# Low-rank FFN products in two steps, norms without an epsilon instruction, and a new order of a decoder's work on eight cores

## The diff under test

- Low-rank FFN: `rank_product` and `uv_copy` go. A new stage `rank` multiplies a group by U1, tiled four times over the columns, so that its 32 results stand in each of four blocks of 32 partitions; ScalarE copies them out; the four hidden products use 32 rows each, at their own place in the array. U1 and V1 come with the late weights, not in a load of their own.
- Norms: `guard` goes. The statistics get a third triple (0, 0, EPS * D) that GpSimd sets once, and the aggregate takes it in.
- Denominators are computed on VectorE, not ScalarE; reciprocals and ratios are taken by sequence, and the output product waits by sequence.
- The DMA that places the ones is issued by ScalarE's queue.
- All five order lists and the banks are new.

```diff
     "tensor": """
-        keys.0@0 values.0@1 taps_sum@2 spectra.0@3 taps_spectrum@2 turn0.0@0 spectra.1@4 turn0.1@2 any_rows@5
-        turn0.2@6 gates.0@0 spectra.2@3 inverse.0@2 pen_turn@4 gates.1@0 mixes.0@6 inverse.1@3 inverse.2@6
...
+        keys.0@0 keys.1@1 taps_sum@2 taps_spectrum@3 any_rows@2 spectra.0@0 turn0.0@3 spectra.1@4 turn0.1@5
+        spectra.2@6 turn0.2@0 inverse.0@7 spectra.3@2 gates.0@7 mixes.0@5 inverse.1@6 inverse.2@0 finals.0@6
...
     "sync": """
-        load_x.0 load_x.1 load_x.2 load_states load_x.3 load_keys load_mask load_early load_first load_split
-        load_rows load_ranks load_gu_high load_gu_low load_ctx place_ones store_keys.00 load_late store_keys.01
...
+        load_ctx load_states load_x.0 load_x.1 load_split load_keys load_mask load_x.2 load_x.3 load_first
+        load_rows load_early load_gu_high load_late store_keys.00 store_keys.01 store_keys.02 load_gu_low
...
-LATE = [(n, P) for n in ("woT", "aWT", "xWqT", "xWkT", "xWvT", "xWoT", "dist", "V2")]
+LATE = [(n, P) for n in ("woT", "aWT", "xWqT", "xWkT", "xWvT", "xWoT", "dist", "U1", "V1", "V2")]
...
     def stats(self, dve, g, x, ready):
         dve.eng.wait_ge(*ready)
         for b in range(GB):
-            last = dve.eng.bn_stats(self.st[:, g, b, :], x[:, b, :])
+            last = dve.eng.bn_stats(self.st[:, g, b, 0:6], x[:, b, :])
         dve.mark(last, self.name, "stats", g)
 
-    def moments(self, dve, g):
+    def moments(self, dve, g, guards=None):
         dve.eng.wait_ge(*dve.done(self.name, "stats", g))
+        if guards is not None:
+            dve.eng.wait_ge(*guards)
         for b in range(GB):
             last = dve.eng.bn_aggr(self.mv[:, g, b, :], self.st[:, g, b, :])
-        dve.mark(last, self.name, "variance", g)
-
-    def guard(self, dve, g):
-        dve.eng.wait_ge(*dve.done(self.name, "variance", g))
-        dve.mark(dve.eng.tensor_scalar(self.ve[:, g, :], self.mv[:, g, :, 1], EPS, None, ALU.add),
-                 self.name, "moments", g)
+        dve.mark(last, self.name, "moments", g)
 
     def rstd(self, pool, g, dve):
         pool.wait_ge(*dve.done(self.name, "moments", g))
-        pool.tensor_tensor(self.rs[:, g, :], self.ve[:, g, :], self.half[:], ALU.pow).then_inc(self.rstd_ready, 1)
+        pool.tensor_tensor(self.rs[:, g, :], self.mv[:, g, :, 1], self.half[:], ALU.pow).then_inc(self.rstd_ready, 1)
 
...
-    norm_room = [sb("n_st", [P, G, GB, 6]), sb("n_mv", [P, G, GB, 2])]
-    norm_room += [sb("n_" + n, [P, G, GB]) for n in ("ve", "rs", "nb")] + [half]
+    norm_room = [sb("n_st", [P, G, GB, 9]), sb("n_mv", [P, G, GB, 2])]
+    norm_room += [sb("n_" + n, [P, G, GB]) for n in ("rs", "nb")] + [half]
...
-            def rank_product():
-                out = banks.take(pe, "uv", 0, (uv_ready, 1))
-                pe.wait_ge(late_loaded, 32)
-                pe.matmul(out[:, 0:FC * P], ranks[:, 0:P], ranks[:, P:(1 + FC) * P], start=True,
-                          stop=True).then_inc(uv_made, 1)
+            def rank(g):
+                by_feature("rank", g, (rank_ready, g + 1), xT2_ready, w["U1"], xT[:, g])
 
             turn2 = transpose("turn2", n2, lambda g: xn[:, g], xT2_ready)
 
             def ffn_hidden(g):
                 outs = [banks.take(pe, ("h", f), g, (h_ready, FC * g + f + 1)) for f in range(FC)]
-                if g == 0:
-                    pe.wait_ge(uv_ready, 1)
-                pe.wait_ge(xT2_ready, g + 1)
+                pe.wait_ge(rank_ready, g + 1)
                 for f, out in enumerate(outs):
-                    pe.matmul(out[:, 0:W], uv[:, f * P:(f + 1) * P], xT[:, g], start=True, stop=True).then_inc(h_made, 1)
+                    at = slice(f * RANK, (f + 1) * RANK)
+                    pe.matmul(out[:, 0:W], w["V1"][at, :], one[at, g], start=True, stop=True,
+                              tile_position=(f * RANK, 0)).then_inc(h_made, 1)
 
...
-                out = banks.take(pe, "num", g, (aT_ready, g + 1))
+                out = banks.take(pe, "num", g, (aT_ready, GB * (g + 1)))
...
-                pe.wait_ge(aT_ready, g + 1)
-                for b in range(GB):
+                for b in range(GB):
+                    pe.wait_ge(aT_ready, GB * g + b + 1)
                     last = pe.matmul(out[:, b * P:(b + 1) * P], wide[:, g, 3, b * P:(b + 1) * P], w["xWoT"],
                                      start=False, stop=(b == GB - 1))
...
             def moments(norm):
-                return lambda g: norm.moments(own, g)
-
-            def guard(norm):
-                return lambda g: norm.guard(own, g)
+                return lambda g: norm.moments(own, g, (half_set, 4) if norm is n0 and g == 0 else None)
 
...
-            def reciprocals(g):
-                dve.wait_ge(den_ready, g + 1)
-                own.mark(dve.reciprocal(wide[:, g, 2], wide[:, g, 1]), "reciprocals", g)
-
-            def ratios(g):
-                dve.wait_ge(*own.done("reciprocals", g))
+            def denominators(g):
+                dve.wait_ge(lq_ready, g + 1)
+                dve.wait_ge(sum_ready, g + 1)
+                for b in range(GB):
+                    cols = slice(b * P, (b + 1) * P)
+                    last = dve.tensor_scalar(wide[:, g, 1, cols], wide[:, g, 0, cols], kv[:, g, b, D:D + 1], 1e-6,
+                                             ALU.mult, ALU.add)
+                own.mark(last, "denominators", g)
+
+            def reciprocals(g, b):
+                cols = slice(b * P, (b + 1) * P)
+                dve.wait_ge(*own.done("denominators", g))
+                own.mark(dve.reciprocal(wide[:, g, 2, cols], wide[:, g, 1, cols]), "reciprocals", g, b)
+
+            def ratios(g, b):
+                cols = slice(b * P, (b + 1) * P)
+                dve.wait_ge(*own.done("reciprocals", g, b))
                 dve.wait_ge(num_made, g + 1)
-                dve.tensor_tensor(wide[:, g, 3], bank("num", g), wide[:, g, 2], ALU.mult).then_inc(aT_ready, 1)
-
+                dve.tensor_tensor(wide[:, g, 3, cols], banks.of["num", g][:, cols], wide[:, g, 2, cols],
+                                  ALU.mult).then_inc(aT_ready, 1)
...
-            def uv_copy():
-                act.wait_ge(uv_made, 1)
-                act.copy(uv[:], bank("uv", 0, FC * P)).then_inc(uv_ready, 1)
+            def place_ones():
+                act.wait_ge(ones_ready, 1)
+                act.dma_start(k6[PR:NR].rearrange("p g s j w -> p (g s) (j w)"),
+                             heads_ones[:].rearrange("p j w -> p (j w)").unsqueeze(1).broadcast_to(
+                                 [4, G * PAIRS, 2 * W])).then_inc(ones_placed, 16)
...
-            def denominators(g):
-                act.wait_ge(lq_ready, g + 1)
-                act.wait_ge(sum_ready, g + 1)
-                for b in range(GB):
-                    cols = slice(b * P, (b + 1) * P)
-                    last = act.activation(wide[:, g, 1, cols], wide[:, g, 0, cols], ACT.Identity, bias=small[:, 0:1],
-                                          scale=kv[:, g, b, D:D + 1])
-                last.then_inc(den_ready, 1)
 
...
+                "rank": copies(columns, "rank", rank_ready, lambda g: one[:, g]), "place_ones": place_ones, "ffn_gelu": ffn_gelu,
...
-                pool.memset(small[:], 1e-6).then_inc(half_set, 1)
+                pool.memset(norm_room[0][:, :, :, 6:8], 0.0).then_inc(half_set, 1)
+                pool.memset(norm_room[0][:, :, :, 8], EPS * D).then_inc(half_set, 1)
...
+        "U1": np.tile(i["L0_ffn_U1"], (1, FC)),
+        "V1": i["L0_ffn_V1"].reshape(RANK, FC, P).transpose(1, 0, 2).reshape(P, P),
```

More of the change, by code:

```diff
@@ L68 @@
[L68 to L92, removed]
@@ new lines @@
+        spectra.2@6 turn0.2@0 inverse.0@7 spectra.3@2 gates.0@7 mixes.0@5 inverse.1@6 inverse.2@0 finals.0@6
+        gates.1@2 mixes.1@0 gates.2@6 mixes.2@2 turn0.3@0 finals.1@6 inverse.3@2 finals.2@6 turn1.0@0 mixes.3@5
+        queries.0@0 gates.3@6 values.0@2 values.1@0 turn1.1@7 turn1.2@3 pen_turn@4 queries.1@7 queries.2@3
+        kv_rows.0@7 kv_rows.1@6 kv_rows.2@5 finals.3@4 kv_rows.3@3 peaks.000@4 peaks.001@0 values.2@2
+        peaks.002@1 peaks.003@7 peaks.010@0 kv_sums.0@4 peaks.011@1 values.3@7 turn1.3@6 peaks.012@0 peaks.013@1
@@ new lines @@
+        turn_shifts.2@7 peaks.313@1 scores.101@4 turn_on.00@6 turn_on.01@2 scores.102@7 scores.103@3
+        scores.110@6 scores.111@2 project.0@7 scores.112@3 weigh.10@1 scores.113@3 scores.200@2 scores.201@1
+        scores.202@3 scores.203@7 turn_shifts.3@2 weigh.11@6 scores.210@2 scores.211@7 turn2.0@6 scores.212@3
+        scores.213@2 turn_raw.10@7 rank.0@6 weigh.20@3 ffn_hidden.0@6271 turn_raw.11@0 weigh.21@5 turn_on.10@2
+        scores.300@0 lows.0@3 turn_on.11@2 scores.301@1 scores.302@5 project.1@2 ffn_out.0@3 turn_raw.20@7
@@ new lines @@
+        turn_raw.21@2 scores.303@6 scores.310@0 scores.311@1 scores.312@5 scores.313@7 weigh.30@2 turn_on.20@5
+        turn_on.21@1 turn2.1@0 weigh.31@7 turn3.0@5 project.2@1 turn_raw.30@2 features.0@5 turn_raw.31@7
```

(55 more changed lines are left out.)

173 lines of the change are left out of this document (66 added, 107 removed).

## The program it belongs to

```python
def _L0_ffn_ref(x, U1, V1, b1, U2, V2, b2):        # 128 -> 32 -> 512 -> 32 -> 128
    P = jnp.einsum('bsd,dr->bsr', x, U1)
    H = jax.nn.gelu(jnp.einsum('bsr,rf->bsf', P, V1) + b1)
    Q = jnp.einsum('bsf,fr->bsr', H, U2)
    return jnp.einsum('bsr,rd->bsd', Q, V2) + b2
...
def _L1_xattn_ref(audio, video, Wq, ...):
    Q, K = jax.nn.elu(Q) + 1.0, jax.nn.elu(K) + 1.0
    KV = jnp.einsum('btd,bte->bde', K, V)
    K_sum = K.sum(axis=1)
    attn_num = jnp.einsum('btd,bde->bte', Q, KV)
    attn_denom = Q * K_sum[:, None, :] + EPS_DENOM
    attn_out = (attn_num / attn_denom) @ Wo.T + bo
    return _layernorm(audio + attn_out, gamma, beta)
...
x = x + _L0_attn_ref(_layernorm(x), ...)      # FFT convolution with gates
x = x + _L0_xattn_ref(_layernorm(x), ...)     # softmax attention on 120 context rows, 16 heads
x = x + _L0_ffn_ref(_layernorm(x), ...)       # low-rank FFN
x = x + _L1_attn_ref(_layernorm(x), ...)      # self attention with a distance bias
x = x + _L1_xattn_ref(_layernorm(x), ...)     # linear attention
x = x + _L1_ffn_ref(_layernorm(x), ...)       # gated FFN, FP4 blocks of 16
```

## The kernel as it stood

| | |
|---|---|
| device time, median of 3 runs | 181.19 us (179.95 to 181.54) |
| profiled execution | 180.61 us, span 178.7 us on its slowest core |
| spans of the eight cores | 172.5 to 178.7 us |
| granted TensorE clock, mean of core 3 (the slowest) | 0.933 |
| TensorE matmul busy | 142.8 us (80%) x1072 |
| VectorE busy | 126.3 us (71%) x418 |
| ScalarE busy | 124.3 us (70%) x314 |
| GpSimd busy | 78.7 us (44%) x124 |
| chain that ended last, by engine | PE 55%, ACT 13%, DVE 12%, DMA 9%, issue 4%, POOL 4% |
| ScalarE copy of a 128x256 tile out of PSUM (L1222) | 373 ns |
| product of the ranks (L704) | 1.1 us |
| one of the 16 GELUs of the low-rank FFN (L1327) | 482 ns |
| landing of the early weights, on the chain | 11.7 us |
| loads: context 256 KB, first 256.5 KB, rows 320 KB | issued behind the early weights |

### Profiler output for the unedited kernel

One profiled execution on the slowest core, in us unless ns is written; L12 is line 12 of the kernel. 1 busy time (PEld: TensorE's weight loads), 2 busy tenths in 40 slices (PEclk: granted clock), 3 DMA queues, 4 the chain that ended last, 5 costly groups with the idle time before them and its releaser, 6 DMA issues.

```text
span 178.7 us, 3356 instructions; the slowest of 8 cores (172.5 to 178.7 us)
## 1 busy us (share of the span) xinstructions
PE 142.8 (80%) x1072; PEld 103.0 (58%) x1072; DVE 126.3 (71%) x418; ACT 124.3 (70%) x314; POOL 78.7 (44%) x124
## 2 busy tenths in 40 slices
PE   0089999975779999999999998795865568839683
PEld 0048885754546667777787776673753324415673
DVE  2848988464946989691668653678899675884981
ACT  8745774996622554799996989987984856764761
POOL 8544849874004200030005351114736668696820
PEclk9999999999979999999999999999699655896999
DMA  4891572779591320000000000000000000000012
GB/s 104 178 285 42 98 245 64 192 204 285 131 214 30 111 60 11 5 4 7 0 4 2 0 4 0 0 0 2 0 4 0 0 0 0 0 2 2 0 35 88
DMA packets 14632, 10.78 MB, mean 60 GB/s; under 512 B 1621, under 2 KB 13686, under 8 KB 14614
## 3 DMA queue, kind: packets, MB, share of 16 engines
q1 hardware_dynamic: 14614, 10.56, 22.8%
HBM read 6.69 MB, written 3.74 MB: 58 GB/s over the span
## 4 chain that ended last, share of the span: by engine, by line
PE 55%; ACT 13%; DVE 12%; DMA 9%; issue 4%; POOL 4%; SPq 2%; DVEq 0%; ACTq 0%
PE bank L835 5%; PE bank L528 5%; PE bank L670 5%; PE bank L651 4%; DMA all_early<-in_all_early 4%; PE bank L655 4%; PE bank L628 4%; PE bank L632 3%; PE bank L715 3%; PE bank L511 3%; ACT xn L284 3%; PE bank L558 3%; DMA q<-s_q 3%; DVE nm L1013 2%; DMA s_q<-q 2%
## 5 line engine op out<-in xcount | busy, mean ns | idle before, releaser
L274 POOL TENSOR_TENSOR n_rs<-n_ve,neg_half 128x2 f32<-128x2 f32 x28 | 20.0, 717 | 58.0 <-DVE n_ve L269 57.1
L1013 DVE TENSOR_REDUCE nm<-bank 128x4 f32<-128x480 f32 x32 | 19.0, 651 | 4.8 <-PE bank L632 4.6
L1305 ACT ACTIVATE probs<-bank 120x512 f32<-120x512 f32 x32 | 17.0, 609 | 5.3 <-PE bank L655 4.9
L835 PE MATMUL bank<-guT,xT 128*128 128x352 f32 x32 | 17.0, 699 | 4.4 <-ACT dnT L1380 2.8
L284 ACT ACTIVATE xn<-x,n_nb,n_rs 128x128 f32<-128x128 f32 x40 | 17.6, 491 | 2.8 <-DVE n_nb L278 2.7
L628 PE MATMUL bank<-pen,identb 128*128 128x480 bf16 x32 | 12.6, 393 | 5.1 <-DMA q<-s_q 2.9
L835 PEld LDWEIGHTS bank<-guT,xT 128*128 128x128 f32 x32 | 8.9, 291 | 10.5 <-issue 6.0
L258 DVE BATCH_NORM_STATS2 n_st<-x 128x6 f32<-128x128 f32 x48 | 11.4, 279 | 4.1 <-DMA x<-in_x 3.7
L1222 ACT COPY xT<-bank 128x256 f32<-128x256 f32 x24 | 9.0, 373 | 7.3 <-PE bank L511 7.2
L632 PE MATMUL bank<-k,q 96*128 96x240 bf16 x64 | 12.7, 283 | 0.0
L655 PE MATMUL bank<-q,k 100*128 100x128 bf16 x128 | 12.4, 218 | 0.0
(11 more groups left out here) (237 smaller groups left out, 422.9 us busy)
## 6 DMA issues: line engine op xcount, KB each, us to landing
k<-s_k SPq DMA_DIRECT2D x8, 192.0 KB, 5.3
q<-s_q SPq DMA_DIRECT2D x4, 384.0 KB, 5.5
s_k<-k SPq DMA_DIRECT2D x2, 384.0 KB, 6.5
s_q<-q SPq DMA_DIRECT2D x4, 192.0 KB, 3.6
all_late<-in_all_late SPq DMA_DIRECT2D x1, 755.0 KB, 10.9
x<-in_x SPq DMA_DIRECT2D x4, 128.0 KB, 2.6
s_k<-k SPq DMA_DIRECT2D x2, 256.0 KB, 4.8
s_q<-q SPq DMA_DIRECT2D x4, 128.0 KB, 3.5
```

The lines of the kernel that those rows point to most:

```text
L274: pool.tensor_tensor(self.rs[:, g, :], self.ve[:, g, :], self.half[:], ALU.pow).then_inc(self.rstd_ready, 1)
L835: pe.matmul(out[:, 0:IN], xT[:, g, b * P:(b + 1) * P], guT[:, i, :], start=True, stop=True).then_inc(gu_made, 1)
L1013: dve.tensor_reduce(nm[:, g, b, :, 2 * i:2 * i + 2].rearrange("p j s -> p s j"), banks.of["peak", u][:, 0:4 * LC].rearrange("p (s j k) -> ...
L1305: act.activation(probs[:, j % 2, 4 * i:4 * i + 4, :].rearrange("p h q -> p (h q)"), banks.of["score", u][0:LC, :], ACT.Exp, scale=float(HD ...
```

## Timing with the edit

The edit saved 3.7% of the run time.

The changed kernel takes 174.94 us (median of 6 runs, 173.0 to 176.03) against 181.19 us; the ratio is 0.963, 95% interval 0.959 to 0.968, so it is faster by about 6.7 us. The profiled execution took 174.95 us, with a span of 173.2 us on core 4, its slowest; the spans of the cores run from 166.3 to 173.2 us.

What follows compares the result with a forecast made beforehand. No one engine bounds the kernel from end to end; latency through VectorE, GpSimd and ScalarE sets its end. The terms sum as 181.2 - 2 - 1 - 0.5 - 0.5 = 177.2 us, range 173.5 to 181.0.

Steps and rivals of the forecast that it cites:

- Low-rank FFN, 2 us on the path: Low-rank FFN: TensorE saves about 4 us, each group gets some 0.9 us more latency, GELUs stay; 2 us gained on path.
- The four hidden products: Low-rank FFN on TensorE: with 32 rows each in their own tiles they overlap, 7.6 us falling to about 2.5 us.
- The rank products: Low-rank FFN on TensorE: four added products cost 1.7 us, while the product of the ranks (1.1 us) goes.
- The extra hop: Low-rank FFN: each group gets one more hop, product and copy, some 0.9 us of latency.
- Epsilon steps, 1 us: Norms on VectorE: 28 steps of 186 ns go; some five lie in sequence on the ending path, saving 1 us.
- Denominators and halves, 0.5 us: Denominators move from ScalarE (3.5 us) to VectorE (about 2 us); output product starts after the first half reciprocal; worth 0.5 us.
- The new order, 0.5 us: Sum's last term: the new order of the rest, beyond the loads, may give 0.5 us.
- Loads, nothing: Start of kernel: about 0.8 MB moves ahead of the early weights; tensor order no longer begins with values; counted as nothing.
- The end as a ladder of latency: From 150 to 165 us: four groups climb norm, product and residual; latency through VectorE, GpSimd and ScalarE sets the end.
- the feared loss of 4 us from the early weights: First inverse transforms: weights land 4 us later, eating all savings, 183 us; slower by over 1% given 0.11.

## Afterwards

### Why the prediction was right in direction and too small in size

The forecast was 177.2 us, a gain of 4 us; measured were 174.94 us, a gain of 6.7 us by the ratio. It was a sum of four independent terms: 2 us for the low-rank FFN, 1 for the epsilon steps, 0.5 for the denominators, 0.5 for the new order.

**The main cause.** The gain is neither the operations' nor the order's alone, but comes from both together. With the new operations in the old order the kernel took 184.57 us, slower than before (ratio 1.016). With the new order and the old operations it took 181.13 us, the same as before (1.000). With both it takes 174.94 us (0.963). Where the time goes is read from stretches between the starts of the same stages, in us (medians of the cores):

| stretch | before | new operations, old order | old operations, new order | both |
|---|---|---|---|---|
| last exponential of the softmax attention to last residual of the low-rank FFN | 19.8 | 21.8 | 20.0 | 18.0 |
| from there to last residual of the self attention | 11.9 | 11.9 | 15.4 | 13.8 |
| from there to last residual of the linear attention | 24.2 | 24.9 | 20.0 | 17.7 |
| from there to last residual of all | 28.8 | 28.9 | 29.4 | 28.8 |

Kernels that do not differ in one of the first three stretches agree in it within 0.1 us; the last varies by some 0.5 us. The gain is made in the linear attention and the low-rank FFN, and part of it is paid for in the self attention. The gated FFN looks much changed and gains nothing: its eight gating products run in 13.2 us instead of 21.1, but they start 2.0 us behind the last residual of the linear attention instead of 3.4 us ahead of it, and leave 13.6 us behind them instead of 11.1. In all ten profiles the end from that residual on takes 28.0 to 29.6 us. What the new order does is to let all groups leave the linear attention before the first gating product, which shortens the linear attention: with only the order of the last part changed and the old operations, it went from 24.2 to 21.9 us. The whole new order has a price in the self attention, 3.5 us, which eats this gain. The new operations, in that order, take 2.0, 1.6, 2.3 and 0.6 us out of the four stretches. In the old order they add 2.0 us in the first and 0.7 in the third.

**The sum by terms.** This is the step that failed: terms were priced one by one, as if each kept its value whatever the order. The three terms of the operations were to give 3.5 us. In the new order they give 6.8 us (1.000 against 0.963); in the old order they lose 2.9 us (1.016). The order, 0.5 us in the sum, gives 0.0 us with the old operations and 9.6 us with the new ones (1.016 against 0.963). That the forecast came out on the right side owes something to luck, since the same sum without its last term would have promised 3.5 us for the operations in the old order. Put back alone in the new order, the old FFN costs 2.8 us, the epsilon steps 2.8 us and the denominators on ScalarE 3.2 us, each with 1.5 to 1.7 us either way.

- *Low-rank FFN, 2 us on the path.* Right in the new order: 2.8 us by the time and 2.0 us by the profile, up to the FFN's last residual. The working behind it was less exact. The four hidden products overlap as forecast; their busy time fell from 7.6 to 2.9 us, where 2.5 us was forecast, and on the chain a group costs 0.64 to 0.68 us. The Trainium skill, "TensorE: Matmul & The Clock Gate", section "Why this matters for your kernels", states that products of few rows run concurrently when each stands at its own group of 32 rows, with four such of 512 columns measured at 3.07 times; here, with 256 columns, the busy time shrank 2.6 times. The rank products took some 0.67 us a group, 2.7 us in all, where 1.7 us was forecast. So TensorE saves 7.6 - 2.9 - 2.7 + 1.1 = 3.1 us; the forecast wrote about 4 us, and its own terms give 4.5. The extra hop, forecast at 0.9 us, made it 2.2 us instead of 1.0 from the end of the last group's input copy to its first GELU in the old order, where nothing covered it; there the new operations took 21.8 us up to the FFN's last residual instead of 19.8.
- *Epsilon steps, 1 us.* Undersized: 2.8 us by the time, 2.2 us by the profile. The forecast counted five steps of 0.19 us in sequence on the path of one group. With the steps put back the loss is spread: 0.7 us in the self attention and 1.1 us in the linear attention, where VectorE is busy for 19.1 of 20 us from 120 to 140 us (18.8 in the changed kernel). That the steps of every group cost there, and not only those of one, is my reading of it; no run took single steps out. In the old order, with the epsilon steps and the denominators both changed and the old FFN, no gain was seen (181.34 beside 181.69 us).
- *Denominators and halves, 0.5 us.* Most undersized: 3.2 us. They cost VectorE 2.3 us as forecast (about 2), and the reciprocals take the same time in halves. The forecast left the wait out: with the denominators back on ScalarE, behind its other work, the reciprocals waited 2.8 us for them, where they wait for nothing in the changed kernel. What the halves are worth without the move was not tried.
- *The new order, 0.5 us.* Near the mark with the old operations, and wrong as a term, since without it the rest gives nothing.
- *Loads, nothing.* This held. The first residual starts at 24.7 us against 23.5, and the last exponential at 89.0 against 88.4, while kernels with nothing changed ahead of it had that exponential as late as 90.5 us; the feared loss of 4 us from the early weights did not come.
- *The end as a ladder of latency.* This held too: the 28.8 us behind the linear attention stayed, though the gate-and-up products in it became shorter.

**Not the clock, as far as was tried.** The gate-and-up products ran at half the clock for much of the old stretch and had 9.1 us of the old kernel's chain, which looked like a cause after the fact: their summed time fell from 21.4 to 16.9 us. But with the new order and the old operations it is 16.9 us as well, and the time was that of the kernel before. Unread matmuls put into the kernel before brought it to 16.3 us, and the time stayed (180.82 us, ratio 0.997, interval 0.993 to 1.001); they stand on the chain themselves with some 4 us, so a gain of that size may hide there. What the clock is worth by itself in the old order, and whether it helps in the new one, is not shown.

**What stays open.** Which moves within the new lists make the difference is known for the last part only: that part's order alone, with the old operations, gave 179.51 us (ratio 0.988, interval 0.980 to 0.997). How much the positions that I chose for stages put back or put in add to the times of 184.57 and 181.13 us was not measured either.

### What to carry to other kernels

Where every engine walks a fixed list, an operation saved can be worth nothing until the lists are made for it, and a new list can be worth nothing until the operations are: judge and measure them together, and read an ablation of either alone with care. A shorter product that needs one more hop between engines wants other work placed in the gap, or it loses. In a stretch where one engine is busy for over nine tenths, price what leaves it by all its uses there, and not by those of one group's path; here that was argued and not tested by itself. And place a gain between marks that stand at the same point of the work in both kernels: by the gating products, which the new order moved, the gain seemed to lie in the gated FFN, and by the residuals it lies ahead of it.

### What the runs showed of the hardware that was not expected

- The granted clock can rise much and change little: with unread matmuls the gate-and-up product's median fell from 794 to 459 ns on the slowest cores, at no measurable change in time, though the unread matmuls took 12.9 us of TensorE themselves.
- A fixed triple added to the statistics brings epsilon into the aggregate at hardly any cost: 167 to 170 ns for nine numbers, 161 to 164 ns for six, where the separate step took 186 to 202 ns.
- A reciprocal on VectorE costs by element: 914 ns for 128x128, 1,739 ns for 128x256, so halving it loses almost nothing.
